# Cross attentions with heads of 8: which operand of the values matmul is stationary, and how its result reaches the output projection

### Which function is being tuned?

```python
resampled = take_along_axis(query_seq, top_idx)      # top_k of a router's score; here a rank below 64 gates the query
q = einsum('bcd,ed->bce', resampled, q_w)            # 16 heads of 8
kv = einsum('bsd,ed->bse', value_seq, kv_w); k, v = split(kv, 2, axis=-1)
scores = einsum('bhcd,bhsd->bhcs', q, k) / sqrt(d)
att = einsum('bhcs,bhsd->bhcd', softmax(scores, axis=-1), v)
att = att.transpose(0, 2, 1, 3).reshape(B, C, H * d)
att = einsum('bce,de->bcd', att, out_w)
out = zeros_like(query_seq).at[arange(B)[:, None], top_idx].set(att * top_w[:, :, None])
```

### What was edited?

The values and the ones become the stationary operand, 32 columns at a time: for each pair of heads, one block of 128 rows (two heads of 64 keys) by 32 columns, in which the pair's values stand in 16 columns and zeros in the other 16. The four pairs of a step go to four quarters of the array's columns and of the result's partitions; the two steps accumulate in the same result. A second set of four matmuls has ones in the place of values and writes the sums, repeated over the 8 rows of each head, beside them. The probabilities stream, 256 columns to a matmul. The result so has head columns on its partitions and queries along the free dimension: the two transposes and ScalarE's copy go, and the order of the head columns (by pairs) is put into the output weights on the host. Reciprocals are taken of 128x256 elements in the place of 128x32.

```diff
-    FILLS = 3
+    FILLS = 6
-        self.V = sb("V", [P, B, H // 2, 2, self.HD + 1], F32)
+        self.V = sb("V", [P, B, H // 2, P // 4], F32)
+        self.key_ones = sb("key_ones", [P, 2, P // 4], F32)
-        self.rsum = sb("rsum", [P, QT, H], F32)
-        self.On = sb("attn_out", [P, QT, H, self.HD], F32)
-        self.OT = sb("attn_out_T", [P, S], F32)
+        self.R = sb("one_over_sum", [P, S], F32)
+        self.On = sb("attn_out_T", [P, S], F32)
...
+    def columns(self, u, a):
+        return slice(16 * u + 8 * a, 16 * u + 8 * a + 8)
...
-        act.wait_ge(m.sem.pool_step, self.FILLS)
+        act.wait_ge(m.sem.pool_step, 1)
...
-                last = nc.scalar.copy(self.V[rows, c * B // 2:(c + 1) * B // 2, :, a, 0:self.HD], own)
+                for u in range(2):
+                    last = nc.scalar.copy(self.V[rows, c * B // 2:(c + 1) * B // 2, 4 * u:4 * u + 4, self.columns(u, a)],
+                                          own[:, :, 4 * u:4 * u + 4])
...
-        for a in range(2):
-            for i in range(2):
-                p = 2 * (2 * s + a) + i
-                for t in range(QT):
-                    at = (t * H + 2 * p) * e
-                    last = nc.tensor.matmul(m.o_banks[ph.quads.bi][:, at:at + 2 * e],
-                                            self.PT[:, n % 2, a, i * S + t * P:i * S + (t + 1) * P],
-                                            self.V[:, k, p, :, :].rearrange("p a e -> p (a e)"), start=True, stop=True)
+            pe.wait_ge(m.sem.pool_step, self.FILLS)
+        for what in range(2):
+            for c in range(4):
+                own = self.V[:, k, 4 * s + c, :] if what == 0 else self.key_ones[:, s, :]
+                last = nc.tensor.matmul(m.o_banks[ph.quads.bi][self.group(c), what * S:(what + 1) * S], own,
+                                        self.PT[:, n % 2, c // 2, c % 2 * S:(c % 2 + 1) * S],
+                                        start=s == 0 and what == 0, stop=s == 1 and what == 1)
...
-        link(nc.vector.reciprocal(self.rsum[:, :, :], o[:, :, :, self.HD]))
-        nc.vector.tensor_tensor(self.On[:, :, :, :], o[:, :, :, 0:self.HD],
-                                self.rsum[:, :, :].unsqueeze(3).broadcast_to([P, QT, H, self.HD]), ALU.mult
-                                ).then_inc(m.sem.o_free, 1)
+        link(nc.vector.reciprocal(self.R[:, :], o[:, S:2 * S]))
+        nc.vector.tensor_tensor(self.On[:, :], o[:, 0:S], self.R[:, :], ALU.mult).then_inc(m.sem.o_free, 1)
...
-    def pe_turn_out(self, pe, order, ph):
-    def act_out(self, act, order, ph):
...
     def pe_out(self, pe, order, ph, w):
         m, nc = self.m, self.m.nc
-        order.copied(pe, ("oT", ph.late.n))
+        pe.wait_ge(m.sem.o_free, ph.late.n + 1)
         bank = order.open(pe, ("out", ph.late.n))
...
-            last = nc.tensor.matmul(bank[:, t * P:(t + 1) * P], self.OT[:, t * P:(t + 1) * P], w.o, start=True, stop=True)
+            last = nc.tensor.matmul(bank[:, t * P:(t + 1) * P], self.On[:, t * P:(t + 1) * P], w.o, start=True, stop=True)
...
-                        if ph.late:
-                            heads.pe_turn_out(pe, order, ph)
...
-                        if ph.late:
-                            heads.act_out(act, order, ph)
...
+    def by_pairs(w):
+        return w.reshape(2, 4, 2, 8, -1).transpose(1, 0, 2, 3, 4).reshape(P, -1)
```

More of the change, by code:

```diff
@@ L1481, in pool_fill @@
         m, nc = self.m, self.m.nc
-        link(nc.gpsimd.memset(self.V[:, :, :, :, :], 0.0))
-        for a in range(self.FILLS - 1):
-            link(nc.gpsimd.memset(self.V[self.half(a), :, :, a, self.HD:], 1.0))
+        link(nc.gpsimd.memset(self.V[:, :, :, :], 0.0))
+        link(nc.gpsimd.memset(self.key_ones[:, :, :], 0.0))
+        for u in range(2):
+            for a in range(2):
+                link(nc.gpsimd.memset(self.key_ones[self.half(a), u, self.columns(u, a)], 1.0))
     def pe_keys(self, pe, order, w):
@@ L1632, in pe_values @@
         k = ph.quads.n
-        n, e = k * self.STEPS + s, self.HD + 1
+        n = k * self.STEPS + s
         pe.wait_ge(m.sem.exp_done, n + 1)
@@ L1654, in dve_values, with pe_out @@
         dve.wait_ge(m.sem.pv_done, self.STEPS * (ph.late.n + 1))
-        o = m.o_banks[ph.late.bi][:, 0:QT * H * (self.HD + 1)].rearrange("p (t h e) -> p t h e", t=QT, h=H)
-        link(nc.vector.reciprocal(self.rsum[:, :, :], o[:, :, :, self.HD]))
-        nc.vector.tensor_tensor(self.On[:, :, :, :], o[:, :, :, 0:self.HD],
-                                self.rsum[:, :, :].unsqueeze(3).broadcast_to([P, QT, H, self.HD]), ALU.mult
-                                ).then_inc(m.sem.o_free, 1)
-    def pe_turn_out(self, pe, order, ph):
+        o = m.o_banks[ph.late.bi]
+        link(nc.vector.reciprocal(self.R[:, :], o[:, S:2 * S]))
+        nc.vector.tensor_tensor(self.On[:, :], o[:, 0:S], self.R[:, :], ALU.mult).then_inc(m.sem.o_free, 1)
+    def pe_out(self, pe, order, ph, w):
         m, nc = self.m, self.m.nc
         pe.wait_ge(m.sem.o_free, ph.late.n + 1)
[L1664 to L1667, removed]
-    def act_out(self, act, order, ph):
[L1670 to L1674, removed]
-        order.copied(pe, ("oT", ph.late.n))
         bank = order.open(pe, ("out", ph.late.n))
         for t in range(QT):
-            last = nc.tensor.matmul(bank[:, t * P:(t + 1) * P], self.OT[:, t * P:(t + 1) * P], w.o, start=True, stop=True)
+            last = nc.tensor.matmul(bank[:, t * P:(t + 1) * P], self.On[:, t * P:(t + 1) * P], w.o, start=True, stop=True)
         last.then_inc(m.sem.work_full, 1)
@@ L3551, in packed @@
     p["L0_xattn"] = dict(
-        q=w["Wq"].T, k=w["Wf"][0:D].T, v=w["Wf"][D:].T, o=w["Wp"].T[:, None], bq=w["bq"][:, None], bk=w["bf"][0:D, None],
-        bv=w["bf"][D:, None], bo=w["bp"][None], a=np.stack([w["Aq"], w["Af"], w["Ap"]], 1),
+        q=w["Wq"].T, k=w["Wf"][0:D].T, v=w["Wf"][D:].T, o=by_pairs(w["Wp"].T)[:, None], bq=w["bq"][:, None],
+        bk=w["bf"][0:D, None], bv=by_pairs(w["bf"][D:, None]), bo=w["bp"][None],
+        a=np.stack([w["Aq"], w["Af"], by_pairs(w["Ap"].T).T], 1),
         bT=np.stack([w["Bq"].T, w["Bf"][0:D].T, w["Bf"][D:].T, w["Bp"].T], 1))
@@ L3580, in packed @@
     kv = x["L2_xattn_kv_w"]
-    p["L2_xattn"] = dict(q=x["L2_xattn_q_w"].T, k=kv[0:D].T, v=kv[D:].T, o=x["L2_xattn_out_w"].T[:, None],
+    p["L2_xattn"] = dict(q=x["L2_xattn_q_w"].T, k=kv[0:D].T, v=kv[D:].T, o=by_pairs(x["L2_xattn_out_w"].T)[:, None],
                          factors=c["c_factors"], router=x["L2_xattn_router_w"].T, before=c["c_before"])
```

### What does the profiler show before the change?

One profiled execution on the slowest core, in us unless ns is written; L12 is line 12 of the kernel. 1 busy time (PEld: TensorE's weight loads), 2 busy tenths in 40 slices (PEclk: granted clock), 3 DMA queues, 4 the chain that ended last, 5 costly groups with the idle time before them and its releaser, 6 DMA issues. The chain is left out here.

```text
span 6317.9 us, 74273 instructions
## 1 busy us (share of the span) xinstructions
PE 5678.6 (90%) x28194; PEld 3155.5 (50%) x28194; DVE 2966.9 (47%) x6274; ACT 2225.4 (35%) x3920; POOL 995.2 (16%) x1422
## 2 busy tenths in 40 slices
PE   6999989999799799999997978888989967997999
PEld 2445654444354455555553335555754435884443
DVE  4663323332566455545544545555545533444443
ACT  1332114444233354444442434442123312332443
POOL 1221000000122133333330014441000000000000
PEclk8996559999799899999998989997569977998999
DMA  2000000000000000000000000000000010000000
GB/s 71 1 0 1 1 1 0 1 0 0 17 1 0 1 1 1 1 1 1 1 1 15 1 33 1 1 1 1 1 1 0 0 44 0 0 0 1 1 0 14
DMA packets 9846, 34.16 MB, mean 5 GB/s; under 512 B 1196, under 2 KB 6828, under 8 KB 8516
## 3 DMA queue, kind: packets, MB, share of 16 engines
q1 hardware_dynamic: 8784, 28.17, 1.2%
q10 hardware_dynamic: 756, 1.80, 0.1%
HBM read 27.87 MB, written 2.10 MB: 5 GB/s over the span
## 5 line engine op out<-in xcount | busy, mean ns | idle before, releaser
L2899 PE MATMUL expert_sum<-hidden,L_ffn_weights 128*128 128x512 f32 (+1 forms) x1600 | 857.0, 619 | 0.0
L3054 DVE TENSOR_TENSOR hidden<-hidden,weight_wide 128x512 f32<-128x512 f32 (+1 forms) x736 | 508.1, 691 | 709.8 <-ACT hidden L2979 701.3
L2979 ACT ACTIVATE hidden<-hidden_up,L_ffn_weights 128x512 f32<-128x512 f32 x576 | 395.8, 687 | 633.6 <-PE hidden_up L2880 633.5
L2880 PE MATMUL hidden_up<-tokens_T,L_ffn_weights 128*128 128x512 f32 x1152 | 600.1, 604 | 0.0
L2899 PEld LDWEIGHTS expert_sum<-hidden,L_ffn_weights 128*128 128x128 f32 (+1 forms) x1600 | 282.3, 192 | 309.4 <-issue 276.9
L2880 PEld LDWEIGHTS hidden_up<-tokens_T,L_ffn_weights 128*128 128x128 f32 x1152 | 221.9, 194 | 274.3 <-issue 246.7
L2102 ACT ACTIVATE probs_T<-scores_T 128x1024 f32<-128x1024 f32 (+1 forms) x256 | 235.8, 921 | 314.8 <-PE scores_T L2090 313.9
L805 ACT ACTIVATE probs_T<-scores_T 128x1536 f32<-128x1536 f32 x128 | 185.7, 1450 | 428.5 <-PE scores_T L787 428.5
L737 DVE TENSOR_REDUCE negmax<-work 128x4 f32<-128x1024 f32 (+1 forms) x192 | 233.5, 1219 | 173.7 <-PE work L728 173.7
L3046 DVE TENSOR_TENSOR hidden<-hidden_up,gate 128x512 f32<-128x512 f32 (+1 forms) x224 | 154.5, 690 | 310.8 <-ACT gate L2974 310.4
L787 PE MATMUL scores_T<-Q_slots,QK_T 32*128 32x512 f32 x768 | 297.8, 657 | 0.0
(11 more groups left out here) (445 smaller groups left out, 10070.9 us busy)
## 6 DMA issues: line engine op xcount, KB each, us to landing
L_ffn_weights<-L_ffn_weights_dram SPq DMA_DIRECT2D x1, 5244.0 KB, 17.2
L_ffn_weights<-L_ffn_weights_dram SPq DMA_DIRECT2D x1, 4184.0 KB, 18.0
L_ffn_weights<-L_ffn_weights_dram SPq DMA_DIRECT2D x1, 3108.0 KB, 14.5
L_ffn_weights<-L_ffn_weights_dram SPq DMA_DIRECT2D x1, 2276.0 KB, 9.3
L_xattn_weights<-L_xattn_weights_dram SPq DMA_DIRECT2D x1, 2124.0 KB, 8.6
L_xattn_weights<-L_xattn_weights_dram SPq DMA_DIRECT2D x1, 2115.0 KB, 7.7
out_dram<-X SPq DMA_DIRECT2D x1, 2048.0 KB, 8.7
L_attn_weights<-L_attn_weights_dram SPq DMA_DIRECT2D x1, 1184.5 KB, 5.2
```

What stands on the lines that cost most here:

```text
L2880: nc.tensor.matmul(m.up_banks[j % 4][0:x.rows, :], x.up, mine, start=True, stop=True).then_inc(sem.hidden_full, 1)
L2899: nc.tensor.matmul(m.y_banks[g % 2][:, :], x.down, hidden[0:x.rows, j % RING, :], start=c == 0 and down_bias is None, stop=c == N - 1).the ...
L2979: nc.scalar.activation(hidden[0:x.rows, j % RING, :], m.up_banks[j % 4][0:x.rows, :], x.act, bias=0.0 if x.bias is None else x.bias).then_ ...
L3054: nc.vector.tensor_tensor(own, own, wide[0:x.rows, n % 3, :], ALU.mult).then_inc(sem.scaled, 1)
```

### What were the times without the change?

| what | value |
|---|---|
| median time of 3 runs | 6287.87 us (6282.65 to 6297.63) |
| the profiled execution: time, span | 6319.67 us, 6317.9 us |
| TensorE busy with matmuls, whole span | 5678.6 us (90%) |
| VectorE, ScalarE, GpSimd busy | 2966.9, 2225.4, 995.2 us |
| stage of layer 0, window 520 to 905 us: TensorE busy, granted clock | 367.00 of 385.00 us, 0.52 |
| stage of layer 2, window 4325 to 4690 us: TensorE busy, granted clock | 327.37 of 365.00 us, 0.52 |

### What happened to the run time?

The kernel now needs 3.5% less time.

The changed kernel takes 6071.39 us (median; 6069.0 to 6101.11) against 6287.72 us (6282.65 to 6297.63): the ratio is 0.9654, with a 95% interval of 0.9624 to 0.9685. That is 216 us less, inside the forecast range, and one and a half times the forecast gain of 140 us.

The account below looks back on a forecast made before the run. TensorE was taken to bound both stages. Shorter values steps (85 us) and dropped transposes (20 us) gave 105 us, or 6183 us; 35 us for a partial clock rise made the forecast 6148 us, between 5995 and 6200.

Parts of the forecast that it names:

- TensorE sets the time, so what leaves its list leaves the time: Both stages: TensorE busy 89.8 of 90 us in layer 0, 89.6 in layer 2; work removed saves time nearly one for one.
- Four quarters of the columns run at once, a step of 2.1 us: Values step: two sets of four concurrent matmuls take 2.1 us instead of 3.43; 64 steps give back 85 us.
- The transposes are worth 20 us: Two transposes dropped in each of 32 phases: about 0.6 us a phase, 20 us in all.
- A partial rise of the clock, 35 us in the likeliest case: Dense streaming may lift TensorE from 1.2 to 2.4 GHz for part of a phase: 35 us, little over even odds.
- The busy share: TensorE's 89.8 of 90 us busy in layer 0, at clock 0.50, was taken to show that it sets the time.
- VectorE's wider reciprocal lies off the path: The wider reciprocal on VectorE, like ScalarE's copies, was claimed to lie off the path; no time was counted for it.
- VectorE's share in layer 2 and the waits between the engines would stop the gain: With the full clock throughout, VectorE's half of layer 2's time and engine waits would cap the gain at some 250 us.
- Quarters one after another, 6500 us: Values step: eight matmuls run serially at about 0.9 us, 7 us a step, kernel about 6500 us; slower overall given 0.04.

### Why was the prediction right, and where its sum was short?

The change turned the attention's values matmul round (values stationary in quarters of the columns, probabilities streaming) and dropped two transposes a phase. It made the kernel 216 us faster, 6071 in the place of 6288 us. Two causes share it about evenly, by the estimate below. TensorE's list got shorter: a step of values takes 1.86 us at the old clock in the place of 3.43. And TensorE's clock rose, because the step now streams densely: in layer 0's stage from 1.2 to 2.4 GHz in all but its first phases, which with the shorter list took the phase from 21.04 to 10.77 us.

- *TensorE sets the time, so what leaves its list leaves the time.* Right for the kernel before: 89.8 of 90 us busy, and the stages shrank by 221 us. In the changed kernel it no longer holds: TensorE waits in every phase.
- *Four quarters of the columns run at once, a step of 2.1 us.* Right: 1.86 us at 1.2 GHz, where the old step took 3.43 us, and four quarters took 0.85 us where one full-width matmul of as many columns took 1.16 us. The Trainium skill, "TensorE: Matmul & The Clock Gate", part "Measured speedup vs the span model", has three column tiles at 2.38 times one; the trace agrees that they overlap, but the factor was not measured here.
- *The transposes are worth 20 us.* Too high for where the kernel ended. With transposes and copy put back alone (the projection waiting for them, their result unused) it took 6077.6 us, within the scatter of the changed kernel, and the two stages were 4.5 us longer.
- *A partial rise of the clock, 35 us in the likeliest case.* This is the term that was mis-sized. The saved work alone, at the old clock, is estimated at 64 steps x (3.43 - 1.86) = 100 us and 20 us for the transposes. The stages gave back 221 us, so about 100 us are the clock's, and nearly all of that is layer 0's: of its 152 us some 60 are saved work, and of layer 2's 69 us as many. The prediction named the mechanism, but gave the rise little more than even odds, for part of a phase, from no row that could decide it; in layer 0 it lasted the whole phase. Two runs show that it is more streaming in the values step that lifts the clock. With 64 of its 256 columns streamed, less work and nothing else changed, layer 0's clock was 0.52, its stage 252 us in the place of 192, and the kernel took 6160 us. With four dense matmuls added to every step of the kernel before, sparse loads and transposes kept, layer 0's clock was 1.00 and the kernel took 6184 us, 1.7% less than before.
- *The busy share.* The prediction read 89.8 of 90 us busy as a full engine, and did see that the stretch was sparse. The records' busy share says nothing of the clock here: 99.8% at 0.50 before, 85% at 1.00 after. The Trainium skill, same page, section "What's actually happening", has activity release a throttle that is on by default; the two runs agree: with more streamed the throttle was off, with less it was on.
- *VectorE's wider reciprocal lies off the path.* It grew from 0.35 to 1.75 us, a size that the trace of before already had for reciprocals of that shape elsewhere (1.74 us). Narrowing it alone (the reciprocals of 32 queries used for all 256) gained nothing (6079 us). But it was hidden behind another wait: with VectorE's router ranks moved to the end of the phase, the kernel took 6098 us with the wide reciprocal (0.9682 of before, 0.9645 to 0.972) and 6047 us with the narrow one (0.9609, 0.9575 to 0.9643), and layer 2's stage 260.8 and 225.5 us, where the changed kernel has 253.9. So in layer 2 the reciprocal is on the path as soon as the ranks are off it.
- *VectorE's share in layer 2 and the waits between the engines would stop the gain.* Right in kind. In layer 2, where VectorE has more to do, TensorE waits for it at the end of a phase, up to 2.4 us, and the mean clock is 0.65. The waits set that stage more than the clock does: with the ranks moved alone its clock was 0.72, but TensorE waited up to 2.9 us elsewhere and the stage was 7 us longer; with the waits cut, by ranks and narrow reciprocal together, the clock was 0.77 and the stage 28 us shorter. That a wait brings the clock down is not shown. The prediction put this limit at some 250 us of gain in all, which no row gives.
- *Quarters one after another, 6500 us,* the strongest way to the other side, did not happen.

Left open: what moves the clock in layer 2, which stayed at 0.50 in the first phases of the steady state although TensorE waited 0.8 us at most there, and how much of layer 2's remaining time would go at a steady full clock.

### What carries over to other kernels?

When a stage shows TensorE busy all the time at half its clock, price a change to its matmuls twice, at either clock, and look for the stretch that streams least: here the clock gave nearly as much again as the saved work. Then look at what the faster engine will wait for, because a term that was off the path (a reciprocal, a rank) is on it at the new speed, and two waits in a row hide each other until both are shortened.

### What did the runs show of the hardware beyond that?

Adding work made a kernel faster: 256 matmuls more took 1.7% off the time of before, by the clock. Four float32 matmuls of 256 columns in the four column quarters took 0.85 us at 1.2 GHz and 0.46 us at 2.4 (630.30 to 630.76). A reciprocal of 128x256 elements from PSUM takes 1.75 us where a product of the same shape takes 0.42, and one of 128x32 takes 0.35: some 6 ns for each further column.
